# Two graph layers with residual norms on one core: TensorE's program without the 72 products ahead of its first real one

**Profile.** The page is one execution under the profiler, slowest core; times in us unless marked ns, Lnnn a source line. Parts: engine busy times, 40 slices in busy tenths (PEclk is TensorE's granted clock), DMA queues, the critical chain, the costliest instruction groups (busy, mean ns, idle before and its releaser), DMA issues.

```text
span 215.5 us, 2923 instructions
## 1 busy us (share of the span) xinstructions
PE 167.0 (77%) x1053; PEld 84.1 (39%) x1053; DVE 125.5 (58%) x389; ACT 75.1 (35%) x126; POOL 65.3 (30%) x80
## 2 busy tenths in 40 slices
PE   4999701022222899999999999999999998999990
PEld 4844300000000245554454444475456553444450
DVE  3866800400000399888989968796989322766572
ACT  6585630200000089533237426351411120422332
POOL 7777777777773000000007703330000000000000
PEclk9999955555555599999999999999999999999999
DMA  6999897000000067199111101600000000122114
GB/s 173 389 340 318 268 359 294 0 0 1 0 0 0 3 193 223 55 314 363 52 50 52 2 0 48 162 7 5 0 0 0 3 2 9 50 100 97 60 66 146
DMA packets 12999, 22.65 MB, mean 105 GB/s; under 512 B 4478, under 2 KB 5662, under 8 KB 12850
## 3 DMA queue, kind: packets, MB, share of 16 engines
q1 hardware_dynamic: 7570, 18.17, 24.5%
q10 hardware_dynamic: 3280, 3.07, 4.1%
q0 software_dynamic: 2128, 1.16, 2.5%
HBM read 16.70 MB, written 5.68 MB: 104 GB/s over the span
## 4 chain that ended last, share of the span: by engine, by line
PE 65%; issue 21%; DVE 6%; POOL 4%; DMA 2%; ACT 0%; DVEq 0%; POOLq 0%
PE acc L1313 18%; PE acc L1246 16%; PE acc L1397 10%; PE tr L1246 7%; POOL found L611 3%; PE tr L1227 3%; PE tr L1232 3%; PE tr L1397 2%; DMA found<-in_adj,top_i 2%; PE acc L1421 2%; PE tr L1352 1%; PE tr L1387 1%; DVE st L845 1%; DVE y L894 1%; DVE hot L864 1%
## 5 line engine op out<-in xcount | busy, mean ns | idle before, releaser
L1246 PE MATMUL acc<-xs,adjT 128*128 128x512 f16 (+1 forms) x176 | 46.3, 401 | 23.2 <-issue 22.6
L1313 PE MATMUL acc<-adjT,x1s 128*128 128x512 f16 (+3 forms) x264 | 52.4, 354 | 0.0
L606 POOL DMA_INDIRECT ed_adj<-in_adj,ed_idx x47 | 46.5, 989 | 14.5 <-issue 14.0
L1246 PEld LDWEIGHTS acc<-xs,adjT 128*128 128x128 f16 (+1 forms) x176 | 16.6, 99 | 49.6 <-issue 34.0
L1313 PEld LDWEIGHTS acc<-adjT,x1s 128*128 128x128 f16 (+1 forms) x264 | 25.0, 98 | 23.4 <-issue 0.6
L1397 PE MATMUL acc<-whl,xs 128*128 128x512 f16 (+1 forms) x108 | 23.8, 370 | 0.0
L611 POOL DMA_INDIRECT found<-in_adj,top_i x8 | 8.7, 1086 | 49.0 <-DVE top_i L927 46.9
L658 ACT ACTIVATE st<-st,co 128x1 f32<-128x1 f32 x11 | 3.2, 292 | 50.4 <-DVE st L846 48.5
L894 DVE SCALAR_TENSOR_TENSOR xd<-tr,co,x_sb 128x512 f32<-128x512 f32 x1 | 0.8, 750 | 33.3 <-remote 33.3
L1232 PE MATMUL tr<-bit_eye,adjT 128*128 128x65 f16 x121 | 6.9, 195 | 15.5 <-issue 15.5
L1246 PE MATMUL tr<-xs,adjT 128*128 128x512 f16 (+1 forms) x66 | 15.2, 379 | 0.0
(11 more groups left out here) (273 smaller groups left out, 225.8 us busy)
## 6 DMA issues: line engine op xcount, KB each, us to landing
stage<-in_adj_T SPq DMA_DIRECT2D x9, 704.0 KB
x_sb<-in_x SPq DMA_DIRECT2D x3, 768.0 KB
sums_dram<-y ACTq DMA_DIRECT2D x6, 256.0 KB
sums_dram<-xd ACTq DMA_DIRECT2D x5, 256.0 KB, 3.7
out<-y SPq DMA_DIRECT2D x5, 256.0 KB, 2.0
stage<-in_adj_T SPq DMA_DIRECT2D x3, 384.0 KB, 6.0
hot<-row_dram SPq DMA_DIRECT2D x1, 1024.0 KB
stage<-in_L_gnn_weight SPq DMA_DIRECT2D x1, 1024.0 KB, 5.3
```

The lines of the kernel that those rows point to most:

```text
L606: nc.gpsimd.indirect_dma_start(out=ed_adj[0:EP, c:c + 1], out_offset=None, in_=adj_flat, in_offset=bass.IndirectOffsetOnAxis(ap=ed_idx[0:E ...
L1246: last = mm(sum_bank(i)[:, :], adjT[0:width[k], k, i * P:(i + 1) * P], xs[0:width[k], half, k, :], start=(k == 0 and half == 0), stop=(k = ...
L1313: ins = mm(mix_bank(u)[:, 0:j - i], x1s[0:width[k], half, k, f * P:(f + 1) * P], adjT[0:width[k], k, i:j], start=(k == 0 and half == 0), s ...
```

**Old kernel.**

| | before |
|---|---|
| median of 3 runs | 219.9 us (216.61 to 219.93) |
| profiled execution | 217.24 us |
| its span | 215.5 us |
| its granted TensorE clock, mean | 0.888 |
| TensorE busy | 167.0 us (77%), 1053 products |
| VectorE busy | 125.5 us (58%) |
| ScalarE busy | 75.1 us (35%) |
| GpSimd busy | 65.3 us (30%) |

**Computes.**

```python
def attention(x, adj, pairs, Wq, bq, Wk, bk):
    sub, obj = pairs[:, 0], pairs[:, 1]
    q = (x[sub] @ Wq.T + bq).reshape(-1, 8, 64)
    k = (x[obj] @ Wk.T + bk).reshape(-1, 8, 64)
    att = ((q * k).sum(-1) / np.sqrt(64)).T
    scores = zeros((8, n, n)).at[:, sub, obj].set(att)
    scores = where(adj == 0, -inf, scores)
    scores[:, di, di] = 1e-07
    return softmax(scores, axis=2).sum(axis=0) / 8 @ x

x = layernorm(x + attention(x, adj, pairs, Wq, bq, Wk, bk))
x = layernorm(x + adj @ (x @ weight) + bias)
```

**Change tried.** The helper that issues products of the ones matrix and its one call are taken out. The two waits around the call stay.

```diff
         @block.tensor
         def _(pe):
             mm = nc.tensor.matmul
 
-            def keep_warm(n):
-                for _ in range(n):
-                    mm(tr[2][:, 0:P], ones16[:], ones16[:], start=True, stop=True)
-
             def words(t, ks):
...
             pe.wait_ge(consts, 4)
-            keep_warm(72)
             pe.wait_ge(bit_eye_ready, T)
             for g, (a, b) in enumerate(FIRST_PARTS):
```

**After the run.** Slower: a run takes 3.0% more time than it did.

The kernel without the 72 products is slower: 224.88 us (median of ten executions, 222.67 to 225.6) against 218.48 us for the kernel before, measured ten times as well (216.61 to 219.93). One more execution of the changed kernel, of 227.85 us, was in a slower state and is left out. The ratio is 1.030, with a 95% interval of 1.025 to 1.035. That is 6.4 us more.

What follows compares the result with a forecast made beforehand. The prediction took TensorE's slow issue from 26.48 to 70.63 us as the next bound. It summed 11.1 - 0.9 (shorter slow issue) - 0.6 (lower clock, net) = 9.6 us less, 219.9 to 210.3 us, range 203 to 221 us.

Steps and rivals of the forecast that it cites:

- The stretch of 45 us in which TensorE gives out one product every 2.1 to 2.8 us (the slow stretch) sets the next stage's start: TensorE, 26.48 to 70.63 us: taken as the kernel's next bound, with nothing in the trace that TensorE waits for.
- It ends when GpSimd's gathers do: TensorE's slow issue was to recover when GpSimd's 47 gathers are over, still near 70.6 us after the change.
- A supply of instructions that runs dry at a place in TensorE's program: Slow issue on TensorE, claimed to begin 72 products of real work later, near 36 us, once the warming products are gone.
- the 11.1 us that hung on it: Gain from 72 real products done before TensorE's slow issue: about 46 wide and 26 narrow, 10.1 + 1.0 us.
- The rival that the prediction named: TensorE's slow issue begins at 26 us whatever has run; 2.2 us lost to lower clock, 222 us; no separate chance given.
- The lower clock at the start costs real work at most 2.2 us: TensorE's first real products: loss of at most 72 x (84 - 54) ns; with a sooner start, net 0.6 us.
- TensorE is without a gap behind the slow stretch: TensorE after 70.63 us: busy 32.00 of 32.00 us, so a start nearer to the end of the work should carry through.

**Why the prediction was wrong.**

The main cause of the measured outcome is where a jump lands. TensorE jumps over the code of a branch that is never taken, late in its program. Taking out 72 products and their weight loads moved everything behind them by 144 instructions, and the jump then landed at the very end of a 16 KB block of instructions. TensorE fetched that block, issued one weight load, and had to wait for the next block: 3.42 us idle in place of 0.78, and the products behind it at a lower granted clock (0.79 from 183.00 to 191.20 us, 1.00 before and after), 4.2 us together in the two traces. With only the target moved on, by 32 products in the body that is never entered, the changed kernel took 220.26 us in place of 224.88. With only the target moved to the bad place, by 56 such products, the kernel before took 222.84 us in place of 218.48. So the place is worth 4.6 us of the 6.4 when it is mended in the changed kernel, and 4.4 us when it is put into the kernel before (3.8 us by the lowest three of its four executions, 5.2 us in its trace).

Point by point:

- The stretch of 45 us in which TensorE gives out one product every 2.1 to 2.8 us (the slow stretch) sets the next stage's start: right. It ends when GpSimd's gathers do: right, with 24 of the 47 gathers it ended at 41.05 us in place of 70.63, and the kernel took 188.74 us.
- "A supply of instructions that runs dry at a place in TensorE's program": wrong, and this is the step that failed, with the 11.1 us that hung on it. With 144 instructions fewer ahead, the slow stretch began at 24.5 us, as it had at 25.3 us, and not near 36 us. The two traces agree with that: TensorE's instruction queue fetches a block at 13.95 and at 74.77 us in the kernel before, so that the whole stretch lies between two fetches, and at 29.05 and 88.15 us in the changed one, where a fetch falls into the stretch. In neither does a fetch end it.
- The rival that the prediction named, a slow stretch set by time, with 222 us: right in that nothing moved ahead. What sets the beginning is open; in the six traces it lies at 24.1 to 27.4 us. Its price, 2.2 us, was a third of the 6.4 us that came. That a lag of 2.1 us is indeed there when the slow stretch is over is luck as far as the traces show, for the loss to the clock had been made up before the stretch began, as the next point says.
- The lower clock at the start costs real work at most 2.2 us: the size was right for the products, 4.75 us for the first twelve of 512 columns where full pace takes 2.75. But they started 1.05 us earlier (7.82 against 8.87 us), and the third row tile's sum of 22 such products (tile 2) starts at 20.17 us against 20.28. By that time nothing of the loss is left.
- TensorE is without a gap behind the slow stretch, so that a lead or a lag there is carried to the end: right up to 175 us, but for one gap of 0.50 us (0.35 before), and it left out the one place where the length of the program itself has a price. The gap of 0.78 us behind the branch stood in the trace of the kernel before; it was not asked what would become of it if the program grew shorter.

The prediction also started from 219.9 us, the median of three executions of the kernel before; that of ten is 218.48 us.

What is left of the 6.4 us is about 1.8 us: the changed kernel with the target in a good place takes 220.26 us, 0.8% (0.4 to 1.2%) above the kernel before. In the two traces a lag of 2.1 us is in place when TensorE is back at full pace behind the slow stretch: the changed kernel had 19 products of 512 columns of the running sum left at 70.33 us, the kernel before 12 at 70.63 us, and more of them ran at the lower clock (granted 0.50 from 70 to 76 us, against 0.59). Whether the missing 72 products are its cause is not shown. The point in TensorE's work at which the slow stretch begins varies among kernels that all have them: after 15 of the 22 products of tile 2's sum with 24 gathers, after 20 with the broadcast loads issued late, three short products past the sum in the kernel before, and five past it with 56 products in the body that is never entered. Without them it was after 19 of 22, and after 14 of 22 with 32 products in the body that is never entered.

**What to carry to other kernels.**

Before code is taken out of, or put into, an engine's unrolled program ahead of a jump, look at the gap behind the jump, for the same edit moves its target through the blocks of instructions; here some 4 us came that have nothing to do with what the code did. An edit of dead code, inside the branch that is never entered, moves the target alone, and so both tests a difference for this cause and mends it. And a stall that the profile calls "issue" should be given a cause only after one thing has been checked against the trace: whether the instruction queue's fetches stand where that cause needs them.

**What was not expected of the hardware.**

- The jump not being a cheap instruction: TensorE's COMPARE_BRANCH, taken over that body, took 3.64 us in both kernels and 3.32 to 3.80 us in the four variants, each with a 16 KB fetch begun 1.0 to 1.1 us into it. On the other four engines the same branch took 0.05 to 0.08 us. The Trainium skill, "Advanced Engine Details and Errata", section "Control Flow Timing", has about 108 ns for a compare-and-branch. The traces differ, with less on four engines and far more on TensorE, where a fetch lies inside the branch, and the measurement decides.
- Two blocks wanted one right behind the other are not fetched together: behind the branch 3.3 us lie between the starts of the two fetches in the changed kernel and in the kernel before (180.62 and 183.95 us, 178.45 and 181.79), and 3.05 to 3.5 us in the four variants, though each transfer takes only 0.9 to 1.4 us. In all six traces the second fetch begins 0.7 to 0.8 us after the branch has ended.
- While GpSimd issues its gathers, 1.25 us apart, TensorE's issue fell to one instruction in 0.7 to 2.8 us. That began at 24 to 27 us and ended 4.7 to 5.1 us behind the last gather's start in five traces; with 32 products in the body that is never entered single products came until 8.2 us behind it. From 38 to 70 us only 1 to 2% of the DMA engines' time was in use in the kernel before and in the changed one. With 24 of the 47 gathers the one execution took 29.7 us less than the 218.5 us of the kernel before. The first 13 to 16 gathers, from 6.07 us on, did not slow TensorE; why the later ones do was not found.
